# Paired 64-row score units and a new order of work within an attention block

## The diff under test

A unit contracts over the 64 rows that hold its head, and two units are issued as a pair, one on the lower and one on the upper half (`SIDE` is the order of heads). The maxima scores also use 64 rows. A block begins with the maxima scores, then comes the first pair, the tasks, the second pair and the values. ScalarE copies between the two pairs of exponentials; VectorE does its task, the shift too, after its maximum. The statistics of batches 2 to 7 are split into two portions.

```diff
--- before.py
+++ after.py
@@ -31,6 +31,7 @@
 UNITS = G * 8
 BLOCKS = UNITS // HG
 LEAD = 5
+SIDE = (0, 2, 1, 3)
 HALVES = 2 * B
 EARLY_E = 8
 TURNS = [(e, half) for half in range(2) for e in range(EARLY_E)] + [(e, half) for e in range(EARLY_E, NEXP) for half in range(2)]
@@ -179,8 +180,8 @@
         for k in range(B * BLOCKS):
             for_act, for_dve = passing(k // BLOCKS, k % BLOCKS)
             is_max = for_dve is not None and for_dve[0] == "max_t"
-            ORDER += [("unit", HG * k), ("unit", HG * k + 1), for_dve if is_max else None, ("unit", HG * k + 2),
-                      ("unit", HG * k + 3), for_act, None if is_max else for_dve]
+            ORDER += [("unit", HG * k), ("unit", HG * k + 1), for_dve if is_max else None, for_act, None if is_max else for_dve,
+                      ("unit", HG * k + 2), ("unit", HG * k + 3)]
         ORDER = [item for item in ORDER if item]
         place = {item: n for n, item in enumerate(ORDER)}
 
@@ -486,7 +487,9 @@
                     pool.wait_ge(ln_step[0], 2 * LN_FIRST)
                 if b == 2:
                     pool.wait_ge(ld_x, 16)
-                    pool.wait_ge(ln_step[0], 2 * LN_FIRST + 2 * (TT - 2 * QT) + 11)
+                    pool.wait_ge(ln_step[0], 3 * LN_FIRST)
+                if b == 3:
+                    pool.wait_ge(ln_step[0], 3 * LN_FIRST + 2 * (TT - 3 * QT) + 11)
                 wait(pool, xnt_full, b)
                 for q in range(QT):
                     n = b * QT + q
@@ -630,7 +633,7 @@
                 act.wait_ge(st_full, u + 1)
                 if j % 4 == 0:
                     wait(act, pv_done, 2 * (u // HG) - 2)
-                kt, i = 2 * (j // 4), j % 4
+                kt, i = 2 * (j // 4), SIDE[j % 4]
                 act.activation(probs[:, kt:kt + 2, i, :], bank_of("unit", u).rearrange("p (k q) -> p k q", k=2), ACT.Exp,
                                scale=SCALE).then_inc(exp_done, 1)
 
@@ -687,15 +690,17 @@
             copies = {"xn_t": xn_t_copy, "k": k_out, "q": q_out, "attn_t": attn_t_copy, "x1_t": x1_t_copy, "v": v_out}
             for k in range(B * BLOCKS):
                 b, kk = k // BLOCKS, k % BLOCKS
-                for j in range(HG):
-                    exp(HG * k + j)
-                if k and k % 2 == 0:
-                    heads_copy(k // 2 - 1)
+                exp(HG * k)
+                exp(HG * k + 1)
                 task = passing(b, kk)[0]
                 if task:
                     if task == ("v", 1):
                         act.wait_ge(v_zero[1], 2)
                     copies[task[0]](task[1])
+                exp(HG * k + 2)
+                exp(HG * k + 3)
+                if k and k % 2 == 0:
+                    heads_copy(k // 2 - 1)
                 if b == B - 2 and kk == 1:
                     router_exp(0)
 
@@ -960,23 +965,24 @@
             for k in range(B * BLOCKS):
                 b, kk = k // BLOCKS, k % BLOCKS
                 task, at = passing(b, kk)[1] or ("", 0)
-                if task == "max_t":
-                    shift(at)
                 n = k + LEAD
                 if n < B * BLOCKS:
                     row_max(n)
                     if n % 4 == 3:
                         minus_max(n // 4)
+                if task == "max_t":
+                    shift(at)
                 if task.startswith("heads_t"):
                     normalise(at, int(task[-1]))
                 if task == "wo":
                     residual(at)
+                if task == "logits":
+                    logits_out(at)
+                if task == "wo":
                     x1_statistics(at, 0)
                     if b == B - 1:
                         for step in range(1, 4):
                             x1_statistics(at, step)
-                if task == "logits":
-                    logits_out(at)
                 if 0 < b < B - 1 and kk == 5:
                     x1_statistics(b - 1, 1)
                     x1_statistics(b - 1, 2)
@@ -985,7 +991,9 @@
                 if b == 0 and 1 <= kk < 4:
                     if kk == 1:
                         dve.wait_ge(ld_x, 16)
-                    x_statistics(slice(2 * QT, TT), 2 * LN_FIRST, kk - 1)
+                    x_statistics(slice(2 * QT, 3 * QT), 2 * LN_FIRST, kk - 1)
+                if b == 0 and 4 <= kk < 7:
+                    x_statistics(slice(3 * QT, TT), 3 * LN_FIRST, kk - 4)
                 if b == B - 2 and kk != 1 and kk < PARTS + 1:
                     router(0, max(kk - 1, 0))
                 if b == B - 1 and kk == 6:
@@ -1152,28 +1160,32 @@
                 if masked:
                     for i in range(HG):
                         pe.matmul(sc[:, i, :], ident_b[:, :], maskq[:, b % 2, qt, :], start=True, stop=False)
-                for i in range(HG):
-                    tile = slice(R * i, R * (i + 1))
+                for i in SIDE:
+                    tile = slice(2 * R * (i // 2), 2 * R * (i // 2 + 1))
                     last = pe.matmul(sc[:, i, :], q_stack[tile, b % 2, g, qt * P:(qt + 1) * P], k_pad[s // 2 % KBUFS][tile, i, :],
                                      start=not masked, stop=True)
                 last.then_inc(sc_full, 1)
 
             def scores_t(u, masked):
 
-                b, g, kt, i = u // UNITS, u % UNITS // 8, 2 * (u % 8 // HG), u % HG
+                b, g, kt = u // UNITS, u % UNITS // 8, 2 * (u % 8 // HG)
                 if u % 16 == 0:
                     pe.wait_ge(qshift_ok, u // 16 + 1)
                     if masked and u % UNITS == 0:
                         pe.wait_ge(maskt_ok, b + 1)
-                bank = next_bank("unit", u)
+                pair = [(SIDE[u % HG], next_bank("unit", u)), (SIDE[u % HG + 1], next_bank("unit", u + 1))]
                 if masked:
-                    pe.matmul(bank, ident_b[:, :], maskt[:, b % 2, kt:kt + 2, :].rearrange("p k q -> p (k q)"),
-                              start=True, stop=False)
+                    for _, bank in pair:
+                        pe.matmul(bank, ident_b[:, :], maskt[:, b % 2, kt:kt + 2, :].rearrange("p k q -> p (k q)"),
+                                  start=True, stop=False)
                 for s in range(2):
-                    last = pe.matmul(bank[:, s * NQ:(s + 1) * NQ],
-                                     k_pad[u // 8 % KBUFS][:, i, (kt + s) * P:(kt + s + 1) * P],
-                                     q_shift[:, u // 16 % 2, g % 2, :], start=not masked, stop=not masked or s == 1)
-                last.then_inc(st_full, 1)
+                    for i, bank in pair:
+                        tile = slice(2 * R * (i // 2), 2 * R * (i // 2 + 1))
+                        last = pe.matmul(bank[:, s * NQ:(s + 1) * NQ],
+                                         k_pad[u // 8 % KBUFS][tile, i, (kt + s) * P:(kt + s + 1) * P],
+                                         q_shift[tile, u // 16 % 2, g % 2, :], start=not masked, stop=not masked or s == 1)
+                        if s:
+                            last.then_inc(st_full, 1)
 
             def values(n, kt):
 
@@ -1214,20 +1226,11 @@
                 for k in range(B * BLOCKS):
                     for_act, for_dve = passing(k // BLOCKS, k % BLOCKS)
                     name, at = for_dve or ("", 0)
+                    if k + LEAD < B * BLOCKS:
+                        scores(k + LEAD, masked)
                     scores_t(HG * k, masked)
-                    scores_t(HG * k + 1, masked)
                     if name == "max_t":
                         transpose_max(at, next_bank(name, at))
-                    if k + LEAD < B * BLOCKS:
-                        scores(k + LEAD, masked)
-                    scores_t(HG * k + 2, masked)
-                    scores_t(HG * k + 3, masked)
-                    if k % 2:
-                        values(k // 2, 0)
-                        values(k // 2, 1)
-                    elif k:
-                        values(k // 2 - 1, 2)
-                        values(k // 2 - 1, 3)
                     if for_act:
                         tasks[for_act[0]](for_act[1], next_bank(*for_act))
                     if for_dve == ("logits", 0):
@@ -1236,6 +1239,13 @@
                         transpose_heads(at, int(name[-1]), next_bank(name, at))
                     elif name in ("wo", "logits"):
                         tasks[name](at, next_bank(name, at))
+                    scores_t(HG * k + 2, masked)
+                    if k % 2:
+                        values(k // 2, 0)
+                        values(k // 2, 1)
+                    elif k:
+                        values(k // 2 - 1, 2)
+                        values(k // 2 - 1, 3)
                     if k == B * BLOCKS - 3:
                         pe.wait_ge(max_done, B * BLOCKS)
                         transpose_weights(0, [banks[:, 2, :], banks[:, 3, :]])
```

## The computation

```python
def _mha(Q, K, V, mask, ...):
    q, k, v = Q @ Wq.T + bq, K @ Wk.T + bk, V @ Wv.T + bv      # split into 16 heads of 8
    scores = jnp.einsum('bqhd,bkhd->bhqk', q, k) / jnp.sqrt(D)
    scores = jnp.where(mask[:, None, :, :], scores, -jnp.inf)
    attn = jax.nn.softmax(scores, axis=-1)
    return jnp.einsum('bhqk,bkhd->bqhd', attn, v).reshape(B, Nq, E) @ Wo.T + bo
...
x = x + jnp.tanh(g_xattn[0]) * _mha(_layernorm(x), ctx, ctx, mask, ...)
x = x + jnp.tanh(g_ffn[0]) * experts(_layernorm(x), ...)   # softmax router, top 4, gelu
```

## Baseline

| | before |
|---|---|
| median of 3 runs | 483.39 us (483.0 to 485.27) |
| profiled execution | 480.52 us, span 478.7 us |
| mean granted TensorE clock | 0.989 |
| TensorE busy | 428.6 us (90%) |
| VectorE busy | 374.7 us (78%) |
| ScalarE busy | 319.0 us (67%) |

### One profiled run, no edit

How to read it: one execution, slowest core, us unless ns; L and a number is a source line. 1 busy time by engine, 2 the same in 40 slices (tenths; PEclk the granted TensorE clock), 3 DMA queues, 4 the chain that set the end, 5 groups by cost and what they waited for, 6 DMA issues and landing times.

```text
span 478.7 us, 8158 instructions
## 1 busy us (share of the span) xinstructions
PE 428.6 (90%) x2908; PEld 299.4 (63%) x2908; DVE 374.7 (78%) x483; ACT 319.0 (67%) x483; POOL 143.8 (30%) x255
## 2 busy tenths in 40 slices
PE   4248899999999999999988999979999999999993
PEld 2024465656656556566555667756788888888882
DVE  5568866877878778788988149999788888888885
ACT  2313757767677676777747765876677777777771
POOL 6331244347547475457157440100000000000000
PEclk9999989999999999999989999999999999999998
DMA  8555644533464725656072075205265642323102
GB/s 270 175 148 163 171 120 134 146 105 106 129 201 146 227 79 165 181 155 209 24 221 110 2 233 214 88 1 176 74 195 192 201 137 88 93 110 103 48 0 90
DMA packets 42745, 64.96 MB, mean 136 GB/s; under 512 B 9696, under 2 KB 21360, under 8 KB 42512
## 3 DMA queue, kind: packets, MB, share of 16 engines
q1 hardware_dynamic: 41440, 63.75, 42.6%
q10 hardware_dynamic: 1264, 0.67, 0.5%
HBM read 47.49 MB, written 17.69 MB: 136 GB/s over the span
## 4 chain that ended last, share of the span: by engine, by line
PE 67%; DVE 20%; issue 4%; DMA 3%; ACT 3%; POOL 1%; SPq 1%; DVEq 0%; ACTq 0%; POOLq 0%
PE banks L1281 16%; PE banks L1173 11%; PE banks L1187 10%; DVE maxes L821 10%; PE banks L1157 6%; PE banks L1270 5%; PE banks L1268 5%; PE banks L1269 5%; DVE probs L1000 2%; DVE k_pad L1004 2%; PE banks L1081 2%; PE banks L1085 2%; DMA k_rows<-k_lo 1%; PE banks L1126 1%; DMA q_stack<-q_rows 1%
## 5 line engine op out<-in xcount | busy, mean ns | idle before, releaser
L821 DVE TENSOR_REDUCE maxes<-banks 128x4 f32<-128x2048 f32 x64 | 146.4, 2288 | 38.0 <-PE banks L1157 37.9
L634 ACT ACTIVATE probs<-banks 128x512 f32<-128x512 f32 x256 | 138.1, 601 | 44.5 <-PE banks L1173 42.9
L1173 PE MATMUL banks<-q_shift,k_pad 128*128 128x256 f32 x512 | 102.0, 319 | 4.6 <-ACT q_all L612 3.3
L1173 PEld LDWEIGHTS banks<-q_shift,k_pad 128*128 128x128 f32 x512 | 73.3, 197 | 28.5 <-issue 10.3
L1000 DVE TENSOR_TENSOR probs<-probs,v_one 128x1024 f32<-128x1024 f32 x64 | 78.3, 1225 | 13.5 <-ACT probs L706 12.4
L712 ACT ACTIVATE k_pad<-probs 128x1024 fp32r<-128x1024 f32 x64 | 68.0, 1062 | 29.3 <-PE banks L1281 18.2
L1004 DVE TENSOR_TENSOR k_pad<-probs,k_pad 128x1024 fp32r<-128x1024 f32 x64 | 78.9, 1233 | 7.3 <-ACT k_pad L712 1.8
L706 ACT ACTIVATE probs<-banks,b 128x1024 f32<-128x1024 f32 x64 | 71.3, 1116 | 17.2 <-PE banks L1270 17.2
L1187 PE MATMUL banks<-probs,v_one 128*32 128x256 f32 x1024 | 70.3, 393 | 0.0
L1281 PE MATMUL banks<-k_pad 128*128 128x512 f32 x192 | 49.6, 395 | 4.3 <-DVE k_pad L1004 4.3
L1281 PE MATMUL banks<-k_pad,w_hi 128*128 128x512 f32 x128 | 45.6, 397 | 0.1
(11 more groups left out here) (141 smaller groups left out, 505.0 us busy)
## 6 DMA issues: line engine op xcount, KB each, us to landing
v_one<-expert_weights SPq DMA_DIRECT2D x32, 512.0 KB, 3.7
k_pad<-k_rows SPq DMA_DIRECT2D x128, 64.0 KB, 2.4
k_rows<-k_hi SPq DMA_DIRECT2D x16, 256.0 KB, 3.0
q_stack<-q_rows SPq DMA_DIRECT2D x32, 128.0 KB
w_raw<-in_experts SPq DMA_DIRECT2D x16, 256.0 KB, 4.2
k_pad<-w_kept SPq DMA_DIRECT2D x16, 256.0 KB, 5.0
w_kept<-w_hi SPq DMA_DIRECT2D x12, 256.0 KB, 3.7
w_kept<-w_lo SPq DMA_DIRECT2D x12, 256.0 KB, 4.3
```

The source lines that it names most:

```text
L634: act.activation(probs[:, kt:kt + 2, i, :], bank_of("unit", u).rearrange("p (k q) -> p k q", k=2), ACT.Exp, scale=SCALE).then_inc(exp_done, 1)
L821: dve.tensor_reduce(maxes[:, b % 2, qt, g, :], sc, AX_X, ALU.max).then_inc(max_done, 1)
L1173: last = pe.matmul(bank[:, s * NQ:(s + 1) * NQ], k_pad[u // 8 % KBUFS][:, i, (kt + s) * P:(kt + s + 1) * P], q_shift[:, u // 16 % 2, g % 2 ...
```

## On the chip

New time over old: 1.0893, so slower.

| | before | after |
|---|---|---|
| median | 484.06 us (483.0 to 485.27, 4 runs) | 526.14 us (522.37 to 531.56, 4 runs) |
| ratio | | 1.0893, 95% interval 1.0839 to 1.0946 |
| profiled execution | 480.52 us, span 478.7 us | 531.56 us, span 529.7 us |
| mean granted TensorE clock | 0.989 | 0.895 |
| TensorE busy | 428.6 us (90%) | 440.7 us (83%) |

The change makes the kernel 8.9% slower, 43 us by the ratio and 42 us by the medians. The profiled execution after is the slowest of the four, with a lower clock than the others (0.928 to 0.952), so its trace overstates the loss by some microseconds, and the ratio leaves it out.

What follows compares the result with a forecast made beforehand. It took TensorE's order and length of work, with bank releases, to bound the attention block. Pairs save 30 us, four tenths kept after costs: 0.19 us a block, 12 us; expert stage unchanged. Forecast 471 us, range 456 to 487.

Steps and rivals of the forecast that it cites:

- TensorE's order and the bank releases set the block: Attention stage, 64 blocks of about 3.76 us: no engine is full; order and length of TensorE's work and bank releases decide.
- Two units side by side double the rate and save 0.47 us a block, of which four tenths stay: TensorE's unit pairs on 64-row halves: about 0.47 us saved a block, 30 us over 64 blocks; 12 us kept.
- ScalarE would idle behind some copies: ScalarE in attention: a pair starts only with two of three banks free, so it idles about a pair's latency; no size.
- The maxima scores on 64 rows cost 0 to 0.2 us: TensorE's maxima scores in a block: run two abreast rather than four, perhaps 0 to 0.2 us longer.
- A task between the pairs lets ScalarE copy while TensorE computes, and the keys' copy no longer stands before the next block: Attention block: an offset to the costs, removing waits such as the keys' 0.70 us copy; no size of its own.
- The strongest way to the other side: Attention blocks: strict turns and next block's bank wait behind 2.29 us maxima, 0.2 us more each, 496 us; slower 0.19.
- strict turns: Attention blocks: the two-bank wait makes ScalarE's exponentials and TensorE's pairs alternate; part of the 0.2 us more per block.

## Looking back

### Why the prediction was wrong

It said 471 us and the kernel takes 526.14 us, ratio 1.0893 (1.0839 to 1.0946). The main cause is the new order of work on three shared banks. First, VectorE's shift, put behind its 2.29 us maximum, holds a bank that TensorE needs for the second pair of the same block: putting the shift alone back ahead of the maximum brings 498.52 us, ratio 1.0324 (1.0267 to 1.0381). Second, about 16 us are left after that, and they lie in a turn of TensorE and ScalarE in nearly every block: TensorE waits for exponentials between its two pairs.

- *TensorE's order and the bank releases set the block.* This held. VectorE's maxima and ScalarE's exponentials kept their lengths (2290 and 595 ns), and the idle time before them rose by 56 and 70 us.
- *Two units side by side double the rate and save 0.47 us a block, of which four tenths stay.* This is the step that failed: nothing of the saving stayed. The pair right behind the maxima scores takes 0.27 us in the chain of waits, where two single units took 0.47 us before, but the second one stands behind a wait and takes its whole latency, 0.50 us. Between them is a wait that the kernel before hid: the second pair needs banks that the first pair's exponentials must free, 1.08 + 0.14 us. The block then is 0.67 + 0.27 + 1.08 + 0.14 + 0.50 + 1.00 = 3.66 us, whatever light task (a transpose, the router's logits) is in it; before, blocks with a light task took 3.05 to 3.4 us. The turn comes with the order: with the new order but single units on 128 rows such a block took 3.55 us, and the kernel 507.0 us, ratio 1.0513 (1.0452 to 1.0574). With the halves alone in the old order the kernel took 489.84 us, ratio 1.0152 (1.0091 to 1.0214), so they gained nothing there either: the time that pairs save went into waiting for a bank, 0.60 + 0.14 us, and the blocks that project keys or queries grew from 4.07 and 4.02 to 4.71 and 4.81 us in most batches. That ScalarE would idle behind some copies was said, but put at no price. The Trainium skill's page "TensorEngine Tiling (Array Packing)", section "PSUM Bottleneck", says that tiling speeds up TensorE but not the reading of PSUM; the trace agrees: an exponential, which reads a unit's bank, took 595 ns against 601 before, and TensorE stood up to 1.22 us in a block with a light task for such readings.
- *The maxima scores on 64 rows cost 0 to 0.2 us.* The chain shows 0.67 instead of 0.43 us, yet with the shift put back and the scores on 32 rows again the ratio was 1.0366 (1.025 to 1.0481) against 1.0324 with the shift alone put back, within their scatter: the pair behind the scores grew from 0.27 to 0.48 us. So this term held. The Trainium skill's page "TensorEngine Tiling (Array Packing)", section "Key Properties", says that a change of tiling mode drains TensorE. The trace fits that, as the gain of four tiles is lost again at the pair of 64-row tiles behind them, but does not show it: no run took the change of mode away by itself.
- *A task between the pairs lets ScalarE copy while TensorE computes, and the keys' copy no longer stands before the next block.* Only in part. The copy now stands before the second pair, which needs the bank that it frees: 0.67 us of it still lie on the chain, and a block that projects keys takes 4.32 us in most batches instead of 4.07. Yet tasks between the pairs are better than tasks behind them: with the tasks moved behind the second pair the kernel took 539.17 us, ratio 1.1135 (1.1062 to 1.1209), and a block that projects keys 4.67 us at a granted clock of 1.00. The size of that alone is not settled by that run, as its clock is low too (0.894 to 0.92).
- *The strongest way to the other side: strict turns, and the next block waiting for a bank behind VectorE's maximum; 496 us.* The mechanism was named, but the wait was put at the next block and at 0.2 us. The banks run in turn through first pair, maxima, task and second pair, so the second pair of the same block waits. Fourteen times the chain goes through a maximum of about 2.2 us and the shift of 0.69 us behind it. Such a block takes 5.24 us at a clock of 1.00, and 4.31 us with the shift first, so the late shift costs about 14 x 0.93 = 13 us by these blocks. The strict turns were named too, and they are the second cause above; with the late shift and the clock behind it they came to (526.14 - 484.06) / 64 = 0.66 us a block, not 0.2.
- *What the prediction did not have at all: TensorE's clock.* Behind the wait for the shift the granted clock was 0.57 in a stretch of 4 us, and values took 1.86 us instead of 1.00. With 146 matmuls whose results are not used put into those waits, the block still took 5.24 us, the clock there was 1.00, and the kernel took 513.85 us, ratio 1.0678 (1.0582 to 1.0774). By the ratios some 10 us (8.93 less 6.78% of 484) are the clock behind the shifts, with an interval of about half of that either way, and some 17 us (6.78 less 3.24%) the wait itself, which the blocks above put at 13; the rest is the turn.

That the rest, 3.24%, is the turn was read from traces and not shown by taking the turn away: with the shift put back, blocks without a shift took 3.78 us on average instead of 3.44, which makes 16 us over 48 such blocks, and blocks with a shift no more than before (4.34 and 4.39 us). A fourth bank for units was not tried, as the kernel uses all eight. The split of the statistics was not tried alone either; the first batch, where VectorE does it, took 34.6 us with the shift put back and 34.4 us before, so it shows no cost there.

### What to carry to other kernels

When buffers are shared in a fixed rotation, write down for each item which engine frees the one it will get, and what that engine has to do first: a 0.69 us step queued behind a 2.29 us step holds a bank for both. Shortening TensorE's work in a loop pays only where TensorE does not wait for the readers of its results; count the waits of a block before the columns. A wait can cost twice, by itself and by the clock behind it; filling it with spare work tells the two apart.

### What the runs showed of the hardware

Adding 146 matmuls of 256 columns to TensorE's waits made a kernel about 10 us faster than the same kernel without them, with a mean granted clock of 0.961 to 0.983 rather than 0.895 to 0.952. In four runs of the kernel with the shift put back ahead of its maximum the mean clock differs between runs (0.959 to 0.99) while their times stay within 0.6%, so the clock of a whole run alone does not give its time.
